# Expert rows gathered by token number instead of scattered by slot, in a two-layer transformer kernel

### What does this kernel compute?

```python
xf = x.reshape(-1, d)                        # 2048 x 512
logits = jnp.dot(xf, w_gate)                 # 8 experts
top_logits, top_idx = jax.lax.top_k(logits, 2)
weights = jax.nn.softmax(top_logits, axis=-1)
flat_idx = top_idx.reshape(-1)
sort_order = jnp.argsort(flat_idx)
sorted_x = jnp.take(xf, sort_order // 2, axis=0)
group_sizes = jnp.bincount(flat_idx, length=8)
h0 = jax.lax.ragged_dot(sorted_x, wi_0, group_sizes)   # 512 -> 256
h1 = jax.lax.ragged_dot(sorted_x, wi_1, group_sizes)
out_sorted = jax.lax.ragged_dot(silu(h0) * h1, wo, group_sizes)
out = jnp.take(out_sorted, jnp.argsort(sort_order), axis=0).reshape(-1, 2, d)
out = jnp.einsum('tkd,tk->td', out, weights)           # then x = x + gb * out
```

### What does the change do?

The normalised rows are written to HBM once, in token order, by plain stores through three buffers. A table `filed` holds, for each of the 4096 pairs, a one-hot over the 39 tiles times the token's number and times its weight; `seat` holds a one-hot over the 128 places of a tile. Thirty-two matrix multiplies of the two give `ids` and `wts`: for every place of every tile the token's number and its weight. In the loop GpSimd gathers a tile's rows by these numbers, four buffers deep, and the tile's result is multiplied by its weights when it leaves PSUM. Transposes run two tiles ahead instead of one. At the end GpSimd issues only the gathers, TensorE sums a token's two rows through the identity, and VectorE applies the gate and adds to x. The low parts of seven of the eight experts' input matrices are made by GpSimd instead of VectorE. The zero fill is gone, and a block that clears semaphores is added after the first attention.

```diff
-            zeros, s_zero = ...      # in latent_keys_values
-            sp.dma_start(d_rows.rearrange("(t p) d -> p t d", p=P),
-                         zeros[:, :].unsqueeze(1).broadcast_to([P, TILES, D])).then_inc(s_fill, 16)
...
     # sync
             sp.wait_ge(moe.s_saved, 16)
-            for e in range(E // 2):
-                sp.dma_start(moe.raw[:, e, :], ...).then_inc(moe.s_wi[0], 16)
+            moe.load(sp, 2)
+            for n in range(NT):
+                sp.wait_ge(s_row, n + 1)
+                sp.dma_start(moe.d_rows[n * P:(n + 1) * P, :], stage[n % 3][:, :]).then_inc(s_kept[n % 3], 16)
...
             sp.wait_ge(s_exp, 1)
-            sp.wait_ge(s_sent, 16 * 2 * NT)
-            load_row(0)
-            load_row(1)
+            for i in range(3):
+                sp.wait_ge(s_kept[i], 16 * ((NT - i + 2) // 3))
+            sp.wait_ge(s_ids, 1)
             for j in range(TILES):
                 load_down(j)
-                if j + 2 < TILES:
-                    load_row(j + 2)
                 if j >= 3:
                     store(j - 3)
-            sp.wait_ge(s_up, TILES)
+            for j in range(TILES - 3, TILES):
+                store(j)
             for g in range(NT // 4):
                 sp.dma_start(x[:, 4 * g:4 * g + 4, :], d_res[:, 4 * g:4 * g + 4, :]).then_inc(s_back, 16)
-            for j in range(TILES - 3, TILES):
-                store(j)
...
     # tensor
+            pe.wait_ge(s_filed, 3)
+            for i in range(NP):
+                pe.wait_ge(s_seat, i // CH + 1)
+                mm = nc.tensor.matmul(SEATS, seat[i // CH % 2][:, i % CH, :],
+                                      filed[:, i, :, :].rearrange("p a j -> p (a j)"), start=(i == 0),
+                                      stop=(i == NP - 1))
...
-            pe.wait_ge(s_wlo, E)
+            pe.wait_ge(s_wlo, E - 1)
+            pe.wait_ge(s_dlo, 1)
             turn(0)
+            turn(1)
             for j in range(TILES + 2):
-                if j + 1 < TILES:
-                    turn(j + 1)
                 if j < TILES:
                     up(j)
                 if 1 <= j <= TILES:
                     turn_hidden(j - 1)
+                if j + 2 < TILES:
+                    turn(j + 2)
                 if j >= 2:
                     down(j - 2)
+            for n in range(NT):
+                pe.wait_ge(s_got[n], 32)
+                if n >= 4:
+                    pe.wait_ge(s_new, n - 3)
+                for s in range(2):
+                    mm = nc.tensor.matmul(SUM[n % 4][:, :], t.ident, got[s][:, n, :], start=(s == 0), stop=(s == 1))
+                mm.then_inc(s_sum, 1)
...
     # scalar
+            moe.high(nc.scalar, 0)
             act.wait_ge(s_logit, 1)
             nc.scalar.activation(logit_rows[:, :], psum[0][:, :], ACT.Copy).then_inc(s_lrow, 1)
+            moe.high(nc.scalar, 1)
             for n in range(NT):
                 act.wait_ge(s_turn, n + 1)
-                nc.scalar.activation(rows[:, n, :], TURN[n % 4][:, :], ACT.Copy).then_inc(s_row, 1)
+                if n >= 3:
+                    act.wait_ge(s_kept[n % 3], 16 * (n // 3))
+                nc.scalar.activation(stage[n % 3][:, :], TURN[n % 4][:, :], ACT.Copy).then_inc(s_row, 1)
...
-                nc.scalar.activation(out[j % 3][:, :], OUT[j % 2][:, :], ACT.Copy).then_inc(s_out, 1)
+                nc.scalar.activation(out[j % 2][:, :], OUT[j % 2][:, :], ACT.Copy,
+                                     scale=wts[:, j:j + 1]).then_inc(s_out, 1)
...
     # vector, after `where` (the slot of each pair) is known
+            dve.wait_ge(s_turn, NT)
+            link(tt(reached[:, :, :], where.unsqueeze(2).broadcast_to([P, NP, TILES + 1]),
+                    steps[:, 0:TILES + 1].unsqueeze(1).broadcast_to([P, NP, TILES + 1]), ALU.is_ge))
+            tt(table[:, :, :], reached[:, :, 0:TILES], reached[:, :, 1:TILES + 1], ALU.subtract).then_inc(s_table, 1)
+            link(v.tensor_reduce(begun, reached[:, :, 0:TILES], AX.X, ALU.add))
+            link(tt(inside, where, begun, ALU.subtract))
+            link(v.tensor_scalar(inside, inside, float(P), float(P), ALU.mult, ALU.add))
...
+            tt(filed[:, :, 1, :], table[:, :, :], weight.unsqueeze(2).broadcast_to([P, NP, TILES]),
+               ALU.mult).then_inc(s_filed, 1)
+            for c in range(NP // CH):
+                if c >= 2:
+                    dve.wait_ge(s_met, c - 1)
+                tt(seat[c % 2][:, :, :], steps.unsqueeze(1).broadcast_to([P, CH, P]),
+                   inside[:, c * CH:(c + 1) * CH].unsqueeze(2).broadcast_to([P, CH, P]), ALU.is_equal).then_inc(s_seat, 1)
...
+            dve.wait_ge(s_met, NP // CH)
+            v.tensor_copy(ids[:, :], SEATS[:, 0:TILES]).then_inc(s_ids, 1)
+            v.tensor_copy(wts[:, :], SEATS[:, TILES:2 * TILES]).then_inc(s_wts, 1)
...
-            for n in range(NT):
-                dve.wait_ge(s_scaled, n + 1)
-                nc.vector.scalar_tensor_tensor(out=got[1][:, n, :], in0=got[1][:, n, :], scalar=wts[:, 1, n:n + 1],
-                                               in1=got[0][:, n, :], op0=ALU.mult, op1=ALU.add).then_inc(s_sum, 1)
...
+            gated(0)
+            dve.wait_ge(s_back, 16 * (NT // 4))
+            for n in range(NT):
+                if n + 1 < NT:
+                    gated(n + 1)
+                dve.wait_ge(s_new, n + 1)
+                tt(x[:, n, :], x[:, n, :], new[n % 2][:, :], ALU.add).then_inc(s_add, 1)
+                if n:
+                    statistics(n - 1)
...
     # gpsimd
-            for n in range(NT):
-                pool.wait_ge(s_row, n + 1)
-                for s in range(2):
-                    nc.gpsimd.indirect_dma_start(moe.d_rows[:, :], ... rows[:, n, :], None).then_inc(s_sent, 16)
+            low(0, ORDER[0:4])
+            pool.wait_ge(s_table, 1)
+            for s in range(2):
+                part = slice(s * NT, (s + 1) * NT)
+                nc.gpsimd.tensor_tensor(filed[:, part, 0, :], table[:, part, :],
+                                        tokens.unsqueeze(2).broadcast_to([P, NT, TILES]), ALU.mult).then_inc(s_filed, 1)
+            low(4, ORDER[4:E - 1])
+            for i in range(3):
+                pool.wait_ge(s_kept[i], 16 * ((NT - i + 2) // 3))
+            pool.wait_ge(s_ids, 1)
+            for j in range(TILES):
+                if j >= RING:
+                    pool.wait_ge(s_xt, j - RING + 1)
+                nc.gpsimd.indirect_dma_start(row[j % RING][:, :], None, moe.d_rows[:, :],
+                                             bass.IndirectOffsetOnAxis(ap=ids[:, j:j + 1], axis=0)
+                                             ).then_inc(s_in[j % RING], 16)
...
-            for n in range(NT):
-                if n + AHEAD < NT:
-                    gather(n + AHEAD)
-                pool.wait_ge(s_new, n + 1)
-                nc.gpsimd.tensor_tensor(x[:, n, :], x[:, n, :], new[n % 4][:, :], ALU.add).then_inc(s_add, 1)
```

More of the change, by code:

```diff
@@ L1188, with load, high @@
     WORK = 128
-    ROUTE = 160
+    ROUTE = 166
+    GROUPS = ((4, 5), (6, 7), (0, 1, 2, 3))
+    ORDER = sum(GROUPS, ())
     def __init__(self, t, sem, d_wgate, d_wi, d_wo, d_rows, d_outs):
         self.d_wgate, self.d_wi, self.d_wo, self.d_rows, self.d_outs = d_wgate, d_wi, d_wo, d_rows, d_outs
-        self.raw = t.at("moe_wi", [P, E, KC * 2 * M], F32, 0)
+        self.raw = [t.at(f"moe_wi{e}", [P, KC * 2 * M], F32, 8 * e) for e in range(E)]
         self.lo = t.at("moe_wi_lo", [P, E, KC * 2 * M], FR, 0)
         self.hi = t.at("moe_wi_hi", [P, E, KC * 2 * M], FR, 64)
-        self.wg = t.at("rt_wg", [P, KC, HD], F32, self.ROUTE + 4)
-        self.const = t.at("rt_const", [P, C_END - C_TRI], F32, self.ROUTE + 4.5)
-        self.s_saved, self.s_early, self.s_wi = sem("moe_saved"), sem("moe_early"), [sem(f"moe_wi{i}") for i in range(2)]
+        self.wg = t.at("rt_wg", [P, KC, HD], F32, self.ROUTE + 12.25)
+        self.const = t.at("rt_const", [P, C_END - C_TRI], F32, self.ROUTE + 12.75)
+        self.s_saved, self.s_early, self.s_whi = sem("moe_saved"), sem("moe_early"), sem("moe_whi")
+        self.s_wi = [sem(f"moe_wi{i}") for i in range(E)]
         self.d_const = t.d_const
+    def load(self, sp, group):
+        for e in self.GROUPS[group]:
+            sp.dma_start(self.raw[e][:, :], self.d_wi[e].rearrange("p k w m -> p (k w m)")).then_inc(self.s_wi[e], 16)
+    def high(self, act, group):
+        for e in self.GROUPS[group]:
+            act.wait_ge(self.s_wi[e], 16)
+            act.activation(self.hi[:, e, :], self.raw[e][:, :], ACT.Copy).then_inc(self.s_whi, 1)
     def early(self, sp):
@@ L1203, in early @@
         sp.dma_start(self.const[:, :], self.d_const[:, C_TRI:C_END]).then_inc(self.s_early, 16)
-        for e in range(E // 2, E):
-            sp.dma_start(self.raw[:, e, :], self.d_wi[e].rearrange("p k w m -> p (k w m)")).then_inc(self.s_wi[1], 16)
+        self.load(sp, 0)
+        self.load(sp, 1)
```

(118 more changed lines are left out.)

94 lines of the change are left out of this document (39 added, 55 removed).

### What does the profiler show before the change?

How to read it: one execution, slowest core, us unless ns; L and a number is a source line. 1 busy time by engine, 2 the same in 40 slices (tenths; PEclk the granted TensorE clock), 3 DMA queues, 4 the chain that set the end, 5 groups by cost and what they waited for, 6 DMA issues and landing times. The chain is left out here.

```text
span 2332.8 us, 26376 instructions
## 1 busy us (share of the span) xinstructions
PE 1898.4 (81%) x8864; PEld 1325.2 (57%) x8864; DVE 1191.5 (51%) x2671; ACT 798.1 (34%) x1518; POOL 483.4 (21%) x625
## 2 busy tenths in 40 slices
PE   4586999999772699902996999998847999999996
PEld 2464545554462577702884555554635888888885
DVE  3556555565465344435335565654685444444443
ACT  0213555555214344413002555565205111211111
POOL 0001332331434100062002323321510111111111
PEclk7687999999896799955997999999878999999998
DMA  9042343433325556653002434342403000000001
GB/s 309 0 176 55 73 100 81 107 74 82 104 96 214 183 195 196 200 183 144 1 1 55 107 74 109 76 105 55 167 0 126 18 10 28 28 27 27 27 1 72
DMA packets 90622, 215.11 MB, mean 92 GB/s; under 512 B 27521, under 2 KB 28033, under 8 KB 87681
## 3 DMA queue, kind: packets, MB, share of 16 engines
q1 hardware_dynamic: 85376, 196.75, 28.3%
q0 software_dynamic: 5120, 16.78, 2.1%
HBM read 100.76 MB, written 45.61 MB: 63 GB/s over the span
## 5 line engine op out<-in xcount | busy, mean ns | idle before, releaser
L921 ACT ACTIVATE at_pt<-bank 128x512 f32<-128x512 f32 (+3 forms) x768 | 320.7, 496 | 238.1 <-PE bank L852 237.4
L957 DVE CUSTOM_DVE_ANT_0 bank<-bank,neg_row 128x128 f32<-128x128 f32 (+3 forms) x512 | 241.7, 513 | 247.9 <-PE bank L817 247.7
L817 PE MATMUL bank<-at_ks,at_qs 96*128 96x512 f32 (+3 forms) x768 | 264.7, 388 | 47.7 <-DMA at_ks<-at_kh 32.6
L852 PE MATMUL bank<-at_qs,at_ks 128*128 128x512 f32 (+3 forms) x768 | 266.6, 387 | 28.4 <-ACT at_pt L921 25.8
L842 PE MATMUL bank<-at_pt,at_ve 128*64 128x512 f32 (+3 forms) x1536 | 289.7, 499 | 0.0
L852 PEld LDWEIGHTS bank<-at_qs,at_ks 128*128 128x128 f32 x768 | 139.2, 191 | 171.3 <-issue 74.5
L755 POOL TENSOR_SCALAR_AFFINE_SELECT at_pt<-at_pt 128x256 f32<-128x256 f32 x256 | 104.1, 407 | 536.9 <-ACT at_pt L921 535.3
L1685 PE MATMUL bank<-h_l1b_hi,ffn_whi 128*128 128x512 f32 x512 | 200.2, 391 | 9.8 <-DVE h_l1b_lo L1813 9.8
L817 PEld LDWEIGHTS bank<-at_ks,at_qs 96*128 96x128 f32 x768 | 147.9, 197 | 98.9 <-issue 32.6
L1685 PE MATMUL bank<-h_l1b_lo,ffn_whi 128*128 128x512 f32 x512 | 199.9, 390 | 0.0
L1685 PE MATMUL bank<-h_l1b_hi,ffn_wlo 128*128 128x512 f32 x512 | 199.8, 390 | 0.0
(11 more groups left out here) (304 smaller groups left out, 3383.8 us busy)
## 6 DMA issues: line engine op xcount, KB each, us to landing
moe_wo<-in_L_ffn_wo SPq DMA_DIRECT2D x39, 512.0 KB, 3.7
at_qs<-at_qh SPq DMA_DIRECT2D x128, 128.0 KB, 2.3
at_ks<-at_kh SPq DMA_DIRECT2D x128, 128.0 KB, 2.4
wmod_ring<-in_L_wmod SPq DMA_DIRECT2D x12, 1024.0 KB, 13.4
expert_rows<-lat_zeros SPq DMA_DIRECT2D x1, 9984.0 KB, 28.1
moe_row<-expert_rows SPq DMA_DIRECT2D x39, 256.0 KB, 4.2
expert_outs<-moe_out SPq DMA_DIRECT2D x39, 256.0 KB, 4.4
at_ks<-at_kl SPq DMA_DIRECT2D x64, 128.0 KB, 2.4
```

The lines of the kernel that those rows point to most:

```text
L817: nc.tensor.matmul(bank(n, u)[:, 0:cols], qs[n % 2][0:3 * HD, a, q * P:(q + 1) * P], ks[n % 2][0:3 * HD, a, c * QC:c * QC + cols], start=T ...
L852: nc.tensor.matmul(PS2[u % 3][:, at:QC], ks[p][:, a, tb * P:(tb + 1) * P], qs[p][:, a, c * QC + at:(c + 1) * QC], start=True, stop=True).t ...
L921: nc.scalar.activation(pt[s % PTS][:, a, at:QC], PS2[u % 3][:, at:QC], ACT.Exp).then_inc(s_exp, 1)
L957: nc.vector.tensor_tensor_reduce(out=here, in0=here, in1=t.neg_row[:, QC - n:QC], scale=-1.0, scalar=3e38, op0=ALU.add, op1=ALU.min, accum ...
```

### How long did it take before?

| | |
|---|---|
| time, median of 3 runs (lowest to highest) | 2338.4 us (2334.7 to 2339.26) |
| profiled execution: its time, its span | 2334.54 us, 2332.8 us |
| granted TensorE clock, mean over the span | 0.908 |
| busy: PE, DVE, ACT, POOL | 1898.4, 1191.5, 798.1, 483.4 us |
| zero fill of the row buffer | 9984 KB in one transfer, 28.1 us to landing |
| store of one 256 KB result tile | 4.4 us to landing (median of 39) |
| low part of one expert's input matrices, 128x2048, on DVE | 2284 ns |
| high part of the same, on ACT | 1896 ns |

### What was predicted before the run?

The prediction took TensorE's waits before and after the experts as what the change acts on. Its terms, 15 + 6 + 21 - 2 = 40 us saved, gave 2298 us, with a range of 2280 to 2318 us.

### Faster or slower?

Run time went down by 1.5%.

The changed kernel takes 2303.8 us (median of 4 runs, 2297.29 to 2305.01) against 2338.2 us for the kernel before beside it (median of 4, 2334.7 to 2339.26): a ratio of 0.985 with an interval of 0.9829 to 0.9871, or 34 us less. The profiled execution has a span of 2301.8 us, 31.0 us less than before.

| mark | before | after | stretch, before to after |
|---|---|---|---|
| router logits reach VectorE | 708.71 | 708.73 | nothing gained or lost ahead of the router |
| first transpose of an expert row | 776.1 | 784.6 | 67.4 to 75.9: 8.5 longer |
| last product of the experts ends | 992.29 | 986.34 | 216.2 to 201.7: 14.5 shorter |
| last row statistics end | 1068.61 | 1043.88 | 76.3 to 57.5: 18.8 shorter |
| first operation of the next layer norm | 1073.71 | 1044.64 | 5.1 to 0.8: 4.3 shorter |

A forecast was written before the change was run, and what follows sets the result against it.

The forecast's parts named there:

- 6 in it: Experts' loop: deeper gathers and transposes two tiles ahead win back 6 us, with TensorE busy 180.4 of 190 us.
- 21 behind it: After the last expert multiply: GpSimd left with gathers only, 52 us instead of 73, so 21 us saved.
- 2 lost in an added block: Added block that clears semaphores: costs 2 us.
- the first step: Ahead of the experts' loop: a chain replaces the scatters, 15 us saved after part is lost again.
- the table operations: Ahead of the loop: about five VectorE operations on some 1250 elements, 1.4 us each.
- 23 instead of about 50: Ahead of the loop: the new chain up to the landed first gather takes some 23 us instead of about 50.
- 12 us for all delays: Ahead of the loop: row stores, VectorE's wait for the last transpose and GpSimd's low parts lose part, leaving 15 us saved.
- 8 to 10: Ahead of the loop: 32 small fp32 multiplies take perhaps 8 to 10 us at the lower clock.
- 4.5: Ahead of the loop: a first gather of 1 us, and 3.5 us to landing.
- The other half of the step: Experts' loop: transposes two tiles ahead, which with deeper gathers should win back 6 us.

### Why was the prediction right, and where it was not?

The forecast was 2298 us in a range of 2280 to 2318, as the sum of 15 us saved ahead of the experts' loop, 6 in it, 21 behind it, and 2 lost in an added block. The time is 2303.8 us. The total is right by luck in part, because errors cancelled: the first step is wrong in sign, and the loop and the end gave more than was forecast.

**The main cause of the gain.** It lies in the order of transfers and of GpSimd's work; gathering rows by number is not needed for it. Two pieces make it. In the loop each tile's expert rows are now requested in time: 201.7 us instead of 216.2. Before, the load of a tile's rows stood in the queue behind a load of weights that waits for an earlier tile's last product. Issuing the row load ahead of the weight load in the kernel before, a swap of two lines and nothing else, brings its loop to 195.3 us and the kernel from 2339.24 to 2314.87 us. Behind the loop the stretch from the last product up to the next layer norm is 58.3 instead of 81.4 us. Giving the additions back to GpSimd makes it 69.1 us (2315.98 us for the kernel), putting the reload of x ahead of the last stores again makes it 63.2 us (2312.69 us, a time whose interval overlaps that of the changed kernel). If the two add up, some 7 of the 23.1 us are left; they were not undone together, and the sum on TensorE instead of ScalarE and VectorE was not undone at all.

**Ahead of the loop: 15 us saved was forecast, 8.5 us were lost.** The step counted the table operations at their length on an idle VectorE and gave the rest of the delays a lump. From the known slots to the first transpose it is 44.8 us instead of 54.0, so the new chain saved 9.2 us where the forecast had 23 instead of about 50. But the slots were known 17.7 us later, where the forecast took off 12 us for all delays. Three terms were mis-sized.
- GpSimd's subtractions for the weights' low parts hold VectorE. Three operations on 16 or 32 elements a partition that take 0.17 or 0.18 us took 4.13 to 4.41 us. With the last subtractions made by VectorE instead, the stretch from the logits to the first transpose took 63.6 us instead of 75.9, and the kernel 2295.07 us. The prediction charged these subtractions only to GpSimd. In the kernel before VectorE made all eight low parts in 17.71 us, while TensorE waited for the scatters anyway. The kernel before had shown the effect: one weighing took 3.56 us instead of 0.73 while GpSimd added (lines below).
- The small products that give the slots waited for the last row transposes, and these for stage buffers whose stores stood behind 4 MB of weights (one wait of 12.1 us). The slot computation resumed at 737.0 us, against 719.3 before. With the stores issued first the longest such wait was 1.7 us, but at most 3.6 us reached the loop, which is within the spread of unchanged runs. VectorE's ranking operations, held by GpSimd's first subtractions (12.0 us for three of them instead of 0.75), then ended last, and the slot products ran in 6.41 us at a granted clock of 0.50 instead of 3.41 at 1.00.
- The 32 table products, 64 instructions in the trace, took 13.9 us, not 8 to 10, at a granted clock of 0.50 (1.2 GHz) after 24.5 us of waiting; and the first gathered row was there 9.0 us after its number, not 4.5.

Timelines of GpSimd and VectorE in the kernel before, where both work at once:

```profile
1054.59 4.91 POOL L1584 TENSOR_TENSOR x_l0b<-x_l0b,moe_new 128x512 f32<-128x512 f32 x4
```

```profile
1056.50 3.56 DVE L1548 SCALAR_TENSOR_TENSOR moe_got<-moe_got,moe_wts,moe_got 128x512 f32<-128x512 f32 x1
```

The Trainium skill, page "SBUF — State Buffer", section "Who interferes with whom", says that the port pair that VectorE and GpSimd share is an exclusive lock, held for a whole instruction. The traces agree: the three held operations end where GpSimd's three subtractions end, and a VectorE operation that reads one operand from PSUM keeps its 0.69 us beside GpSimd's additions. One measurement goes further: the weighing of 3.56 us above began during the second of four back-to-back additions and ended 0.56 us after the fourth, so it outlasted more than one GpSimd instruction. On the stores, the page "DMA: Bandwidth & Descriptors", section "Queues, rings and completion order", says that descriptors of one issuing engine are taken in ring order on each transfer engine; the longest landing of a row store, 13.3 us against a median of 2.0, agrees.

**In the loop: 6 us forecast, 14.5 us measured.** The reason, rows requested earlier, was right for its first half; the size was read off the wrong column. TensorE counted as busy for 180.4 of 190 us, which seemed to leave under 10 us. But the busy count hid about half of what late rows cost: with the two lines swapped in the kernel before, idle time in the loop fell from 13.5 to 3.1 us and busy time from 202.7 to 192.2 us, for the same 936 recorded multiplies. The other half of the step, turning two tiles ahead, costs time: in the changed kernel TensorE waits 7.9 us in 13 pieces for VectorE's product behind SiLU, and with the rows turned one tile ahead 3.0 us in one. In a stretch of 150 us it then finishes 747 multiplies instead of 710, as many as plain early loads give (745), and the loop takes 199.7 us instead of 201.7 to 205.5. The kernel's time, 2299.97 us, is not clear of the changed kernel's. Where the last 4 us to the 195.3 us of plain early loads go was not tried.

**Behind the loop: 21 us forecast, 18.8 us measured, and 4.3 us more where the stage closes.** The step held: GpSimd's additions and the order of stores and reload were each worth 5 to 8.5 us from the last product to the last statistics (63.1 and 62.4 us instead of 57.5, or of 54.6 to 55.1 in four runs that left the end alone). The 5.1 us between the last statistics and the next layer norm were not in the sum; they fell to 0.8 us once GpSimd no longer added to the end, and came back as 6.1 us with its additions.

**The fill and the added block.** The zero fill gives nothing and the block costs nothing that can be seen: the router's logits arrive at 708.71 and 708.73 us. The forecast had 2 us for the block, which no run shows; in nine traces this mark lies between 705.5 and 709.7 us, so 2 us would not stand out, and fill and block were not tried apart.

### What carries over to other kernels?

In a loop fed by one transfer queue, ask of each load which wait stands ahead of it in the queue; a load placed behind a wait it doesn't need cost 24 us here, while TensorE looked 95% busy. Work moved to GpSimd is free only while VectorE has nothing on its path that GpSimd can hold; here that was work on operands in SBUF, with one operand as well as with two. Put it where VectorE waits, and look in the old trace for VectorE operations that are several times their usual length. Turning rows further ahead is no gain by itself when it makes TensorE wait for another engine. A forecast that sums a gain of three stages should be checked against each stage, since a right total hid an error of 23.5 us here.

### What did the runs show of the hardware?

- A VectorE operation of 0.17 us can take 4.41 us beside GpSimd subtractions of 4.51 us; the reciprocal among them kept its 0.25 us, and operations with an operand in PSUM their 0.69 us. The held operations read one or two operands from SBUF.
- A held VectorE operation can outlast several GpSimd instructions: 3.56 us instead of 0.73 beside four back-to-back additions of 1.27 us.
- Where GpSimd added and gathered to the end of the stage, the next stage began 6.1 us (kernel before) and 6.8 us (additions given back) after GpSimd's last addition; after the output projection, where GpSimd adds but issues no transfer, 2.2 us. That the transfers make the difference was not tried.
- The same 30 small multiplies took 3.41 us at a granted clock of 1.00 in the kernel before and in the changed one, and 6.41 us at 0.50 where TensorE had waited 2.5 us just before them, after many short waits.
- The identical end took 57.5 us in the profiled execution of the changed kernel and 54.6 to 55.1 us in four other runs, so differences of 2 to 3 us between stages of single traces mean little.
